# Merging eigenpairs on VectorE: selecting copies for blends, poles copied by ScalarE, a scan for the next pole

### Which function is being tuned?

```python
def _L1_gnn_ref(features, A, W1, b1, W2, b2):
    deg = jnp.sum(A, axis=0) + jnp.sum(A, axis=1) - jnp.diagonal(A)
    d_inv_sqrt = jnp.where(deg > 0, jax.lax.rsqrt(deg), 0.0)
    L = jnp.diag(deg) - A
    L_norm = d_inv_sqrt[:, None] * L * d_inv_sqrt[None, :]
    _, U = jnp.linalg.eigh(L_norm)
    agg = jnp.einsum('mn,bnd->bmd', U.T, features)
    h = jax.nn.relu(agg @ W1 + b1)
    out = h @ W2 + b2
    return jnp.einsum('nm,bmd->bnd', U, out)

x = _layernorm(x + _L0_gnn_ref(...))   # 8 Euler steps on a graph, x is (16, 512, 128)
x = _layernorm(x + _L1_gnn_ref(x, adj, L1_gnn_W1, L1_gnn_b1, L1_gnn_W2, L1_gnn_b2))
```

### What does the change do?

Where a value was blended as `(new - old) * flag + old`, a `copy_predicated` writes the new value over the old one where the flag is set. The poles are copied from PSUM by ScalarE, twice: into row 1 (`ds`) and into row 12 (`dp`), over which the rotated poles are then written. The test whether flags changed is one instruction with an accumulated result instead of two. In the merges into 128, 256 and 512 (not `packed`), the sum of squares of a block comes from one reduction over the row, and the next pole on the right from one scan that runs from right to left, restarted at the block ends, and read off on the diagonal by `own_value`; both were taken before in windows of b elements, four times each.

```diff
--- before.py
+++ after.py
@@ -305,6 +305,7 @@
         result_written = sem("result_written")
         couplings_z_ready = sem("couplings_z_ready")
         z_rows_ready = sem("z_rows_ready")
+        poles_copied = sem("poles_copied")
         coupled_rows_ready = sem("coupled_rows_ready")
         permutation_ready = sem("permutation_ready")
         sorted_rows_ready = sem("sorted_rows_ready")
@@ -1349,8 +1350,11 @@
 
             copies = reflector_copies()
             for li, b in enumerate(LEVELS):
+                used = slice(1, min(T * b, N) + 1)
+                act.wait_ge(sorted_rows_ready, 3 * (li + 1))
+                for copy in (1, 12):
+                    nc.scalar.activation(rows[copy][:, used], ps[3][:, 0:min(T * b, N)], ACT.Copy).then_inc(poles_copied, 1)
                 act.wait_ge(z_squares_ready, li + 1)
-                used = slice(1, min(T * b, N) + 1)
                 nc.scalar.activation(rows[9][:, used], rows[4][:, used], ACT.Sqrt).then_inc(z_roots_ready, 1)
                 act.wait_ge(basis_transposed, li + 1)
                 for i in range(T):
@@ -1921,8 +1925,7 @@
                 g(tt(z2, zs, zs, ALU.mult))
                 g(ts(z2, z2, TINY, None, ALU.max))
                 zd = row(3)
-                dve.wait_ge(sorted_rows_ready, 3 * li + 3)
-                g(nc.vector.tensor_copy(ds, ps[3][:, 0:nw]))
+                dve.wait_ge(poles_copied, 2 * li + 1)
                 g(tt(zd, z2, ds, ALU.mult))
 
                 newfl = row(9)
@@ -1943,13 +1946,11 @@
                     g(nc.vector.tensor_tensor_scan(w, fl, zd, 0.0, ALU.mult, ALU.add))
                     g(nc.vector.reciprocal(rz, zz))
                     g(tt(t1, w, rz, ALU.mult))
-                    g(tt(t1, t1, ds, ALU.subtract))
-                    g(tt(t1, t1, fl, ALU.mult))
-                    g(tt(dp, t1, ds, ALU.add))
+                    dve.wait_ge(poles_copied, 2 * li + 2)
+                    g(nc.vector.copy_predicated(dp, fl.bitcast(U32), t1))
                     close_pairs(newfl, before_of(12), before_of(4))
 
-                    g(tt(t1, newfl, fl, ALU.not_equal))
-                    g(nc.vector.tensor_reduce(CHANGED, t1, AX.X, ALU.max))
+                    g(stt(out=t1, in0=newfl, scalar=1.0, in1=fl, op0=ALU.mult, op1=ALU.not_equal, accum_out=CHANGED))
 
                 close_pairs(fl, before_of(1), before_of(2))
                 rotate_pairs()
@@ -1958,22 +1959,20 @@
                 dve.reg_load(changed, CHANGED[0:1, :].bitcast(mybir.dt.int32))
                 with dve.If_ne(changed, 0):
                     with dve.Fori(0, CHAIN):
+                        g.post(nc.vector.tensor_copy(dp, ds))
                         g(nc.vector.tensor_copy(fl, newfl))
                         rotate_pairs()
                         g.restart()
                 nc.vector.tensor_copy(NOTE, ones[:, 0:1]).then_inc(z_squares_ready, 1)
                 dve.wait_ge(z_roots_ready, li + 1)
 
-                zsig, nss = row(5), row(8)
-                g.post(tt(rz, tau, rz, ALU.mult))
-                g(tt(t1, tau, zs, ALU.subtract))
-                g.post(tt(t1, t1, fl, ALU.mult))
+                zsig, nss = row(0), row(8)
+                g.post(nc.vector.memset(cc, 1.0))
+                g(tt(rz, tau, rz, ALU.mult))
                 g(tt(t2, zs, rz, ALU.mult))
-                g.post(tt(zsig, t1, zs, ALU.add))
-                g(ts(t2, t2, -1.0, None, ALU.add))
-                g.post(tt(t2, t2, fl, ALU.mult))
-                g(tt(t1, fl, before_of(5), ALU.mult))
-                g.post(ts(cc, t2, 1.0, None, ALU.add))
+                g(nc.vector.copy_predicated(zsig, fl.bitcast(U32), tau))
+                g.post(nc.vector.copy_predicated(cc, fl.bitcast(U32), t2))
+                g(tt(t1, fl, before_of(0), ALU.mult))
                 g(tt(nss, t1, rz, ALU.mult))
 
                 dve.wait_ge(sorted_vectors_ready, li + 1)
@@ -2003,12 +2002,9 @@
                 g(tt(t2, after_of(8), after_of(8), ALU.mult))
                 g.post(tt(t1, t1, dp, ALU.mult))
                 g(tt(t2, t2, after_of(1), ALU.mult))
+                g.post(tt(kp, kp, after_of(6), ALU.is_gt))
                 g(tt(t1, t1, t2, ALU.add))
-                g(tt(t1, t1, dp, ALU.subtract))
-                g.post(ts(t2, after_of(6), -1.0, 1.0, ALU.mult, ALU.add))
-                g(tt(t1, t1, after_of(6), ALU.mult))
-                g.post(tt(dall, t1, dp, ALU.add))
-                g(tt(kp, kp, t2, ALU.mult))
+                g.post(nc.vector.copy_predicated(dall, after_of(6).bitcast(U32), t1))
                 zf2, pen, dpen = row(2), row(3), row(4)
                 g(tt(zsig, zsig, kp, ALU.mult))
                 g.post(ts(pen, kp, -BIG, BIG, ALU.mult, ALU.add))
@@ -2029,14 +2025,15 @@
                 else:
                     own_value(d4, dall)
                     own_value(act4, kp)
-                    for j in range(T):
-                        q_ = j * P // b
-                        g.post(nc.vector.tensor_copy(rho4[:, j:j + 1], ae2[:, q_ * b + b // 2 - 1:q_ * b + b // 2]))
-                    for j in range(T):
-                        win = window(b, j)
-                        g.post(nc.vector.tensor_reduce(s24[:, j:j + 1], zf2[:, win], AX.X, ALU.add))
-                        g(tt(m1[:, j, win], dpen[:, win], notafter[:, j, win], ALU.add))
-                        g(nc.vector.tensor_reduce(nxt4[:, j:j + 1], m1[:, j, win], AX.X, ALU.min))
+                    per_tile = lambda v: v.rearrange("p (q r) -> p q r", q=nb)
+                    ends, least = row(11), row(10)
+                    g.post(nc.vector.tensor_copy(per_tile(rho4), wide(ae2[:, cut], T // nb)))
+                    g.post(nc.vector.memset(ends, -BIG))
+                    g(nc.vector.tensor_reduce(blk(0), each(zf2), AX.X, ALU.add))
+                    g.post(nc.vector.tensor_copy(per_tile(s24), wide(blk(0), T // nb)))
+                    g(nc.vector.memset(ends[:, b - 1::b], BIG))
+                    g(nc.vector.tensor_tensor_scan(least[:, ::-1], after_of(4)[:, ::-1], ends[:, ::-1], BIG, ALU.min, ALU.max))
+                    own_value(nxt4, least)
                 last4, nlast, g4, h4, org4, t4, lo, hi, gR, gL = (L(i) for i in range(14, 24))
                 val, slp, a_, bb, H, signed, neg, npos, q16, x1 = (L(i) for i in (24, 25, 26, 27, 28, 29, 30, 31, 32, 33))
                 right, nright, nact, sum1, sum2, sum3, far, x2 = (L(i) for i in range(34, 42))
```

### What does the profiler show before the change?

How to read it: one execution, slowest core, us unless ns; L and a number is a source line. 1 busy time by engine, 2 the same in 40 slices (tenths; PEclk the granted TensorE clock), 3 DMA queues, 4 the chain that set the end, 5 groups by cost and what they waited for, 6 DMA issues and landing times.

```text
span 4104.0 us, 62250 instructions
## 1 busy us (share of the span) xinstructions
PE 2870.3 (70%) x13748; PEld 2207.5 (54%) x13749; DVE 3388.4 (83%) x19331; ACT 1096.1 (27%) x4884; POOL 847.6 (21%) x4216
## 2 busy tenths in 40 slices
PE   7999999999999999899888866665013322121078
PEld 6677677776767767668667666664013311010033
DVE  7887999999888888776887777777888998989924
ACT  2322333333333333333444333332000000000013
POOL 3241222222222222222222333332000000000000
PEclk9887999999999999775888755555556666565589
DMA  2000000000000000000000000000000000000001
GB/s 62 1 1 1 1 1 1 1 1 1 1 1 2 1 1 1 1 6 1 1 1 1 1 1 1 1 1 26 0 1 0 1 1 0 0 0 0 0 0 41
DMA packets 14584, 17.39 MB, mean 4 GB/s; under 512 B 1664, under 2 KB 11008, under 8 KB 13952
## 3 DMA queue, kind: packets, MB, share of 16 engines
q1 hardware_dynamic: 14208, 13.42, 1.1%
HBM read 9.22 MB, written 4.19 MB: 3 GB/s over the span
## 4 chain that ended last, share of the span: by engine, by line
DVE 51%; PE 37%; issue 6%; POOL 3%; ACT 3%; DMA 0%; DVEq 0%; POOLq 0%
PE ps L684 7%; PE ps L723 6%; DVE h L2078 4%; PE ps L777 3%; PE ps L710 2%; PE ps L654 2%; PE ps L640 2%; DVE ps L1575 2%; PE ps L702 2%; DVE am L1488 2%; DVE small L1589 2%; PE ps L662 2%; DVE junk L1562 2%; DVE eye L1562 2%; DVE small L1573 2%
## 5 line engine op out<-in xcount | busy, mean ns | idle before, releaser
L684 PE MATMUL ps<-ident 128*128 128x256 f32 x2992 | 874.5, 434 | 0.0
L684 PEld LDWEIGHTS ps<-ident 128*128 128x128 f32 x2992 | 597.8, 214 | 77.6 <-issue 7.0
L723 PEld LDWEIGHTS ps<-UR 128*128 128x128 f32 x2552 | 390.3, 217 | 188.5 <-DVE UR L1646 93.3
L723 PE MATMUL ps<-UR 128*128 128x41 f32 (+17 forms) x2552 | 397.9, 288 | 93.1 <-ACT UR L1280 69.9
L1068 POOL TENSOR_SCALAR small<-small 128x1 f32<-128x1 f32 x511 | 118.4, 232 | 1296.3 <-ACT small L1244 1278.3
L777 PEld LDWEIGHTS ps<-small,ones 128*128 128x128 f32 x766 | 132.2, 209 | 321.8 <-DVE am L1610 302.3
L702 PE MATMUL ps<-UR,ident 128*128 128x18 f32 (+2 forms) x1020 | 239.6, 318 | 89.4 <-DVE UR L1577 89.4
L1264 ACT ACTIVATE small<-lower,small 128x1 f32<-128x1 f32 x383 | 112.9, 295 | 669.9 <-DVE small L1593 669.9
L1242 ACT ACTIVATE small<-ps 128x1 f32<-128x1 f32 x511 | 87.6, 171 | 760.7 <-PE ps L723 760.7
L777 PE MATMUL ps<-small,ones 128*128 128x2 f32 x766 | 152.5, 269 | 160.6 <-DVE am L1610 159.5
L702 PEld LDWEIGHTS ps<-UR,ident 128*128 128x128 f32 x1020 | 195.0, 239 | 100.4 <-DVE UR L1577 100.4
(11 more groups left out here) (621 smaller groups left out, 7600.8 us busy)
## 6 DMA issues: line engine op xcount, KB each, us to landing
out<-xs SPq DMA_DIRECT2D x16, 256.0 KB, 2.3
m<-in_adj SPq DMA_DIRECT2D x1, 1024.0 KB, 5.8
before<-c_before SPq DMA_DIRECT2D x1, 1024.0 KB, 4.7
notafter<-c_notafter SPq DMA_DIRECT2D x1, 1024.0 KB, 8.2
sib<-c_sib SPq DMA_DIRECT2D x1, 448.0 KB, 3.0
own<-c_own SPq DMA_DIRECT2D x1, 384.0 KB, 4.9
iota<-c_iota SPq DMA_DIRECT2D x1, 256.0 KB, 2.7
h<-c_lanes SPq DMA_DIRECT2D x1, 186.0 KB, 2.4
```

Of the source, the lines that this page charges most:

```text
L684: nc.tensor.matmul(ps[1][:, 0:2 * P].rearrange("p (a d) -> p a d", a=2), ident[:, 0:P], ident[:, 0:P].unsqueeze(1).broadcast_to([P, 2, P]) ...
L723: last = nc.tensor.matmul(ps[2][:, 0:2 * npend + 3], over(x_of(j)), flat[:, j, 2 * first:2 * k + 3], start=(j == tp), stop=(j == T - 1))
```

### How fast was the old version?

| | |
|---|---|
| median of 3 runs | 4076.65 us (4064.03 to 4101.07) |
| the profiled execution, its span | 4106.44 us, 4104.0 us |
| mean granted clock of TensorE | 0.768 of full speed |
| busy: PE, VectorE, ScalarE, GpSimd | 70%, 83%, 27%, 21% |
| chain that ended last | DVE 51%, PE 37%, issue 6%, POOL 3%, ACT 3% |

### What did the forecast say?

VectorE's instruction chain through the eight merges was taken to set the end. Savings of 16, 11, 1 to 2, 4.7 and 1.6 us summed to about 35 us, taken as 33, giving 4044 us, range 4016 to 4068 us.

### Faster or slower?

| | before | after |
|---|---|---|
| median of the 20 runs of each | 4066.85 us (4043.6 to 4103.76) | 4034.97 us (4010.96 to 4069.66) |
| the profiled execution, its span | 4106.44 us, 4104.0 us | 4024.18 us, 4022.2 us |
| mean granted clock of TensorE in it | 0.768 | 0.779 |

What follows compares the result with a forecast made beforehand.

Steps and rivals of the forecast that it cites:

- VectorE alone sets the end of the merges: In the eight merges, one chain of VectorE instructions on rows of 16 to 512 elements sets the end; its waits are short.
- A wide selecting copy costs what a multiply costs: Estimate for COPY_PREDICATED, seen only on four elements; at five times a multiply the kernel would end near 4097 us.
- Two operations off the rotated poles: In each merge at full width, the pole blend loses two operations; one full-width operation takes 0.69 us.
- half a microsecond off the flag test: In each merge at full width, testing for changed flags in one instruction with an accumulated result saves about half a microsecond.
- 1.4 us off the signs and scales: Between L1968 and L1994, a fill and two selecting copies replace five operations, saving some 1.4 us of 6.1 at full width.
- 1.9 us off the merged poles: Where the merged poles are formed, three operations go in each merge, 1.9 us at full width.
- 5.3 us at full width, 16 us in three wide merges, 11 us in five narrow ones: Summed saving of the removed operations per full-width merge, over the wide merges, and over narrower ones at 0.63 to 0.27 price.
- The copy of the poles on ScalarE is worth 1 to 2 us, nothing in the last merge: Moving it off VectorE mostly hides it, 1 to 2 us in all; in the last merge it stays in TensorE's path.
- One scan for the next pole: Reduction, scan, fill and four diagonal readings save 4.7 us in the last merge, 1.6 into 256, nothing into 128.
- 2 us taken off because ScalarE may come late in narrow merges: The saving was taken as 33 us instead of about 35, as ScalarE may reach the poles late in some narrow merges.
- Nothing after the merges gives it back: In the work behind the eight merges, none of the saved time is lost again.
- The sum for the merges: All savings on VectorE's chain in the eight merges together, about 35 us.

### Why was the prediction right?

The kernel became faster by 28 us (18 to 38) in its measured ratio, 31.9 us in the medians, and the predicted 33 us and 4044 us (4016 to 4068) fit that. The 4044 us were 33 us off the 4076.65 us that three runs of the kernel before had shown. Its median over 20 runs is 4066.85 us, and so the forecast time lay 9 us above the measured one while the saving was right to about 1 us in the medians. The main cause is shown: the change takes instructions off VectorE's chain in the eight merges, which is what those merges wait for. The merges took 1030.5 us instead of 1067.4, and the edits put back one at a time added 23.1 us (blends), 6.6 us (windows), 4.3 us (two-instruction flag test) and 2.4 us (VectorE's copy of the poles), 36.4 us together. Taken by the edited stretches alone it is 24.5, 6.0, 3.6 and 2.5 us, 36.6 together: the parts add up to the whole.

- **VectorE alone sets the end of the merges.** Right, and tested by adding work: with every selecting copy issued five times the merges took 64.0 us longer and the whole kernel about 70 us. Nothing of it vanished in waits. The chain is not VectorE's alone in every part, though: GpSimd's operations beside it lengthen its instructions by 14.7 us over the merges (an estimate from the traces, the same before and after), and in the last merge VectorE waited 3.27 us for TensorE's sorted couplings where it had waited 2.36.
- **A wide selecting copy costs what a multiply costs.** This was an estimate from a four-element row, and the weakest point of the sum, as four copies in each merge hang on it. It measured 0.730 to 0.737 us against 0.694 us. The Trainium skill, in "VectorE: DVE Perf Modes", section "The TRN2 errata", has (N + 151) / 0.96 ns for an fp32 `tensor_tensor`; 512 elements make 691 ns, and by that the trace agrees: most full-width multiplies last 686 to 694 ns. The selecting copy is a little above it.
- **Two operations off the rotated poles, half a microsecond off the flag test, 1.4 us off the signs and scales, 1.9 us off the merged poles: 5.3 us at full width, 16 us in three wide merges, 11 us in five narrow ones.** Measured: 1.41, 0.87 to 0.93, 1.50 and 1.89 us at full width, 17.2 us in the wide and 11.5 us in the narrow merges. The flag test was sized low: put back alone it cost 0.72 us, and another 0.15 us of its stretch came with the other edits. Scaling a full-width price by the width of each merge served well.
- **The copy of the poles on ScalarE is worth 1 to 2 us, nothing in the last merge.** Right in kind, small by half a microsecond: 2.5 us over the eight merges, 0.10 us in the last. There TensorE's product ends late, and the copy follows it on whichever engine makes it.
- **One scan for the next pole: 8.4 us to about 3.7 in the last merge, 1.6 us saved in the merge into 256, nothing in the one into 128.** Measured 8.4 to 3.74 us; with the windows put back alone, 4.66, 1.45 and -0.14 us.
- **2 us taken off because ScalarE may come late in narrow merges.** That did not happen: in the four narrowest merges the stretch with ScalarE's copy was 0.2 to 0.3 us shorter each.
- **Nothing after the merges gives it back.** This step missed by a small term. The end took 190.0 us after and 186.8 before. Seven kernels were profiled. In four the end took 185.0 to 186.9 us: the kernel before, and the kernel after with the blends, the windows or the two-instruction flag test put back. In three it took 189.5 to 190.0: the kernel after, and the same with the selecting copies issued five times or with the poles copied by VectorE. In these three TensorE's mean granted clock between 20 and 30 us behind the last merge was 0.83, in the four others 1.00. In the kernel after it had risen sooner, to 0.67 in the first 10 us against 0.53 before, and then fell back. In the kernel after (windows view, that stretch alone):

```profile
3852.20:3862.20 10.00, 7.84 (x15) 3.10 (x14) 0.52 (x1) 2.06 (x4) 0.00 (x0) 0.83 0.00 0
```

And in the kernel before:

```profile
3937.20:3947.20 10.00, 7.84 (x19) 3.21 (x18) 0.69 (x1) 2.06 (x4) 0.00 (x0) 1.00 0.00 0
```

The same 7.84 us of busy time hold 19 matmuls at 2.4 GHz, and 15 where the clock fell back to 1.2 GHz for a part of it. TensorE had just come out of merges in which it was busy 22% to 23% of the time. Over the whole end TensorE was busy for 166.6 us after and 163.5 us before, with 480 matmuls each, so the 3.2 us are its own time. Three kernels with only a part of the change put back end like the one before. Whether the change brings the fall about or chance does, one profile of each kernel can't say.

The sum for the merges was 35 us and they gave 36.9. Less the 3.2 us at the end that is 33.7 us, inside the 18 to 38 us of the ratio. That 33 us had been forecast is partly luck: the 2 us taken off for a late ScalarE were not lost, 2 us more than the sum came in the merges, and the 3.2 us lost at the end were not foreseen. The runs can't tell more, since those of one kernel range over about 60 us. That spread comes from the stage ahead of the merges. In seven profiled kernels, all with the same code there, it took 2801.7 us to 2857.6 us, and the mean granted clocks of the whole executions were 0.779 and 0.764. The 20 runs of the kernel after go the same way: 4011 to 4018 us where it was 0.785, 4063 to 4070 us where it was 0.764 to 0.766. Whoever compared only the two profiled executions would have found 82 us, three times the gain.

### What carries over to other kernels?

Where one engine's chain of row operations sets the time, count its operations, price each by the row's width, and sum over all widths: taking ten instructions off each merge on the average was worth what the rows said, here to within 2 us of 37. A blend by 0/1 flags in three operations is one selecting copy, if the old value already lies in the destination; an idle engine can put it there. When the gain is smaller than the spread between executions, compare the stage that was edited between traces, and check the time of a stage that was not.

### What did the runs show of the hardware that was not expected?

- While GpSimd ran a product of 128x512, some VectorE instructions lasted until it was done, or up to 0.3 us longer: a four-element operation 1.19 us instead of 0.17, a multiply of 256 elements 1.37 us instead of 0.43. A reduction of 256 elements beside the first GpSimd operation kept its 0.42 us. So an engine that VectorE never waits for held its chain for 14.7 us of the merges (an estimate, against the median of each form).
- A fill of 512 f32 elements lasts 0.485 us, and the next operation starts 0.41 us after its start where it need not wait for it, against 0.61 us behind a multiply. An operation of one row with constants is cheaper still, at 0.43 and 0.34 us.
- `tensor_tensor_scan` over 512 elements lasts 1.20 to 1.23 us from left to right and 1.23 us from right to left, with both operands and the result reversed. The Trainium skill, in "DVE: opcode table, instruction layouts, handler registers and perf-mode slots", section "Datapath and trigger behaviour", under "Feedback", says that the scan runs at half throughput, and by that the trace agrees: from 256 to 512 elements a scan grows from 0.68 to 1.21 us, a multiply from 0.43 to 0.69.
- Reading a flag into a register and branching on it held VectorE for 0.74 to 1.11 us in each wide merge, more than a full row operation. It was 1.03 us or more in the kernel before and with the blends put back, 0.75 us or less in the five others; the cause is open.
